# Weight-scale sums moved from the query projection into local attention, in an eight-core transformer layer

## The diff under test

All 128 jobs leave A1. Four are emitted after each of the 32 attention groups of A2 instead, after that point's `emit_group_fin`, and all their sums are on VectorE. The two buffers get fixed addresses that stay free through A2; an unused tile is dropped. Separately, 32 reductions of 128x4 elements, which stood behind B3, go into B3's last quarter, four after each row block.

```diff
-        swst = [ov.tensor(f"swst{i}", [128, 1024], F32, 0, 1) for i in range(2)]
+        swst = [ov.tensor("swst0", [128, 1024], F32, 0, 2, at=152736),
+                ov.tensor("swst1", [128, 1024], F32, 0, 2, at=131072)]
...
-            if idx % 2 == 0:
-                k.emit("scalar", lambda s, buf=buf, idx=idx: s.activation(
-                    swst[buf][:], swst[buf][:], AF.Abs,
-                    accum_out=swpart2[:, idx:idx + 1]),
-                    waits=[(s_sw[buf], ldv), (sse, sw_abs_prev[0])], inc=sse)
-                sw_guard[buf] = (sse, sse.n)
-                sw_abs_prev[0] = sse.n
-            else:
-                k.emit("vector", lambda v, buf=buf, idx=idx: v.reduce_sum(
...
+            k.emit("vector", lambda v, buf=buf, idx=idx: v.reduce_sum(
+                swpart2[:, idx:idx + 1], swst[buf][:], AX.X,
+                apply_absolute_value=True),
+                waits=[(s_sw[buf], ldv)], inc=vve)
+            sw_guard[buf] = (vve, vve.n)
...
         for oc in range(NCK):
             for lc in range(4):
-                for _ in range(2):
-                    if swq:
-                        emit_swjob2(swq.pop(0))
...
                         emit_group_fin(finq.pop(0))
                     att_t = tmm.n
                     gidx += 1
+                    for _ in range(4):
+                        if swq:
+                            emit_swjob2(swq.pop(0))
         while finq:
             emit_group_fin(finq.pop(0))
+        while swq:
+            emit_swjob2(swq.pop(0))
...
+                if ht == 3:
+                    v_emit(lambda v, ss=ss: v.reduce_sum(
+                        sr8[:, ss:ss + 1], pg1[:, ss * 4:(ss + 1) * 4],
+                        AX.X), waits=[(sse, last_s[0])])
...
-        fwts = [(sse, b3_sse)]
-        for ss in range(8):
-            v_emit(lambda v, ss=ss: v.reduce_sum(
-                sr8[:, ss:ss + 1], pg1[:, ss * 4:(ss + 1) * 4], AX.X),
-                waits=fwts if ss == 0 else ())
```

More of the change, by code:

```diff
@@ L369, in build_program @@
         vw = ov.tensor("vw", [128, NCK * 256], BF16, 2, 2)
-        expp = ov.tensor("expp", [128, 2 * 1024], BF16, 2, 2)
         expm = ov.tensor("expm", [128, 2 * 1024], BF16, 2, 2)
@@ L1005, in build_program @@
                     ALU.max))
+                if ht == 3:
+                    v_emit(lambda v, ss=ss: v.reduce_sum(
+                        sr8[:, ss:ss + 1], pg1[:, ss * 4:(ss + 1) * 4],
+                        AX.X), waits=[(sse, last_s[0])])
+                    v_emit(lambda v, ss=ss: v.reduce_sum(
+                        sr8[:, 24 + ss:25 + ss], qg1[:, ss * 4:(ss + 1) * 4],
+                        AX.X))
+                    v_emit(lambda v, ss=ss: v.tensor_reduce(
+                        ncol[:, ss:ss + 1], mng[:, ss * 4:(ss + 1) * 4],
+                        AX.X, ALU.min))
+                    v_emit(lambda v, ss=ss: v.tensor_reduce(
+                        sc3[:, ss:ss + 1], mxg[:, ss * 4:(ss + 1) * 4],
+                        AX.X, ALU.max))
             wo_t[buf] = tmm.n
```

## The program it belongs to

```python
# attention: 16 heads of 128, x is 4 x 2048 x 2048
q = x @ w_q.T; k = x @ w_k.T; v = x @ w_v.T
mem_out   = _retrieve(q, memories, memory_norms)       # 4 memories, elu(q)+1
local_out = _local_causal_attention(q, k, v)
out = (g * mem_out + (1.0 - g) * local_out) @ w_o.T
x = _layernorm(x + out)
# feed-forward with ternary weights
def _weight_quant(w):
    s = jnp.clip(jnp.mean(jnp.abs(w)), EPS, None)      # one scale for a whole matrix
    return jnp.clip(jnp.round(w / s), -1.0, 1.0) * s
h = _act_quant(x) @ _weight_quant(w_up).T              # row scale: max |x| over the row
h = jnp.square(jax.nn.relu(h))
x = _layernorm(x + _act_quant(h) @ _weight_quant(w_down).T)
```

## The kernel as it stood

| what | value |
|---|---|
| median time, two runs | 3152.04 us (3149.05 to 3155.04) |
| the profiled execution's own time | 3143.86 us |
| its span | 3142.3 us |
| TensorE matmul busy | 2286.3 us (73%) |
| VectorE busy | 1057.7 us (34%) |
| ScalarE busy | 765.0 us (24%) |
| chain of waits, its three largest shares | TensorE 57%, DMA 18%, VectorE 16% |
| loads of `swst` in that chain | 5% (`wdnT`) and 4% (`wupT`) |

### One profiled run, no edit

How to read it: one execution, slowest core, us unless ns; L and a number is a source line. 1 busy time by engine, 2 the same in 40 slices (tenths; PEclk the granted TensorE clock), 3 DMA queues, 4 the chain that set the end, 5 groups by cost and what they waited for, 6 DMA issues and landing times.

```text
span 3142.3 us, 37911 instructions; the slowest of 8 cores (3109.8 to 3142.3 us)
## 1 busy us (share of the span) xinstructions
PE 2286.3 (73%) x14858; PEld 1455.8 (46%) x14858; DVE 1057.7 (34%) x1329; ACT 765.0 (24%) x1328; POOL 287.8 (9%) x453
## 2 busy tenths in 40 slices
PE   0176775999999999992299999769245993355784
PEld 0022222553453454450288888524124883244673
DVE  0044443112102212216011111444534875655544
ACT  0022222323323322335011111013222223242221
POOL 4100002211220121100101100010000000000000
PEclk9989888999999999996599999769656996667887
DMA  8855555211221121100944844056201452102332
GB/s 125 124 180 174 179 176 147 27 14 14 27 26 12 18 28 14 14 1 0 107 55 57 103 57 55 1 88 137 71 0 56 133 162 77 57 1 81 112 104 108
DMA packets 194597, 229.58 MB, mean 73 GB/s; under 512 B 15091, under 2 KB 162548, under 8 KB 193396
## 3 DMA queue, kind: packets, MB, share of 16 engines
q0 software_dynamic: 134160, 109.10, 22.2%
q1 hardware_dynamic: 59108, 109.66, 11.5%
q10 hardware_dynamic: 1152, 8.39, 0.6%
HBM read 294.23 MB, written 8.39 MB: 96 GB/s over the span
## 4 chain that ended last, share of the span: by engine, by line
PE 57%; DMA 18%; DVE 16%; issue 4%; ACT 3%; POOL 2%; DVEq 1%; ACTq 0%; SPq 0%; POOLq 0%
PE ps_all L764 14%; PE ps_all L486 7%; PE ps_all L466 7%; PE ps_all L1310 5%; PE ps_all L1115 5%; DMA swst<-wdnT 5%; DMA swst<-wupT 4%; PE ps_all L535 4%; PE ps_all L530 4%; PE ps_all L976 3%; DVE swpart L309 2%; PE ps_all L553 2%; DVE wdb L1273 2%; DMA wfd<-wdnT 2%; DMA xTb<-xT 2%
## 5 line engine op out<-in xcount | busy, mean ns | idle before, releaser
L764 PE MATMUL ps_all<-membuf,sigT 128*128 128x256 bf16 x4096 | 449.6, 273 | 53.9 <-DMA membuf<-mem 53.9
L764 PEld LDWEIGHTS ps_all<-membuf,sigT 128*128 128x128 bf16 x4096 | 401.8, 98 | 101.5 <-issue 54.0
L325 PE MATMUL ps_all<-xTb,wqb 128*128 128x512 bf16 x1024 | 268.9, 424 | 245.7 <-DMA wqb<-wqT 146.3
L1310 PE MATMUL ps_all<-wdb,rtq 128*128 128x256 bf16 x2048 | 257.6, 294 | 92.6 <-DVE wdb L1273 53.7
L325 PEld LDWEIGHTS ps_all<-xTb,wqb 128*128 128x128 bf16 x1024 | 105.4, 107 | 408.7 <-issue 324.2
L1310 PEld LDWEIGHTS ps_all<-wdb,rtq 128*128 128x128 bf16 x2048 | 214.6, 105 | 135.5 <-issue 96.3
L1115 PE MATMUL ps_all<-wub,xqT 128*128 128x256 bf16 x2048 | 251.0, 289 | 24.8 <-DVE wub L1043 11.4
L486 PE MATMUL ps_all<-vw,xTb 128*128 128x256 bf16 x2048 | 234.8, 279 | 12.4 <-DVE lsT L434 12.4
L1115 PEld LDWEIGHTS ps_all<-wub,xqT 128*128 128x128 bf16 x2048 | 209.5, 103 | 65.1 <-issue 31.0
L466 PE MATMUL ps_all<-xTb,kw 128*128 128x512 bf16 x1024 | 224.3, 381 | 9.7 <-DMA kw<-wkT 9.7
L486 PEld LDWEIGHTS ps_all<-vw,xTb 128*128 128x128 bf16 x2048 | 204.9, 100 | 46.3 <-issue 18.0
(11 more groups left out here) (161 smaller groups left out, 2193.0 us busy)
## 6 DMA issues: line engine op xcount, KB each, us to landing
swst<-wupT SPq DMA_DIRECT2D x64, 512.0 KB, 4.6
swst<-wdnT SPq DMA_DIRECT2D x64, 512.0 KB, 4.5
membuf<-mem POOLq DMA_DIRECT2D x64, 512.0 KB, 17.7
wfs<-wupT POOLq DMA_DIRECT2D x16, 1024.0 KB, 6.7
wfs<-wupT SPq DMA_DIRECT2D x16, 1024.0 KB, 6.8
wfd<-wdnT SPq DMA_DIRECT2D x16, 1024.0 KB, 6.7
wfd<-wdnT POOLq DMA_DIRECT2D x16, 1024.0 KB, 6.6
xTb<-xT POOLq DMA_DIRECT2D x64, 128.0 KB, 9.2
```

The costliest lines, as they stand in the source:

```text
L325: k.emit("tensor", lambda t, oc=oc, lc=lc, dc=dc, bank=bank: t.matmul(ps[bank][:, 0:CH], wqb[:, dc * D + oc * 128: dc * D + (oc + 1) * 128 ...
L764: k.emit("tensor", lambda t, ss=ss, m=m, dc=dc, bank=bank, buf=buf: t.matmul(ps[bank][:, 0:256], sigT[:, dc * OWN + ss * 128: dc * OWN + ( ...
L1310: k.emit("tensor", lambda t, ss=ss, ic=ic, bank=bank, buf=buf: t.matmul(ps[bank][:, 0:256], rtq[:, qbase(ss) + ic * 128: qbase(ss) + ic * ...
```

## Forecast, written ahead of the run

The prediction took A1 to be bound by the weight-sum jobs' loads, not TensorE. 3152 - 150 + 40 + 8 - 8 = 3042 us, plus a few microseconds for smaller stalls, gave 3045 us, range 3005 to 3085 us.

## On the chip

Change in run time: -2.5%.

The changed kernel takes 3073.86 us (median of 11 runs) where the kernel before takes 3152.04 us. The ratio is 0.9747, with a 95% interval of 0.9722 to 0.9772: about 80 us, or 2.5%, are won. It is faster, as predicted, and lies within the range, 29 us above the predicted 3045 us.

A forecast was written before the change was run, and what follows sets the result against it.

The forecast's parts named there:

- A1 ends about 150 us earlier: In A1, without load waits the same matmuls would take 222 us instead of 374.7 us, ending about 150 us earlier.
- The reading that load, sum and next load follow one another: In A1, a buffer's load, its sum and the next load run in series, 5.86 us for each of 64 steps.
- TensorE's broadcast waits about 5 us once per head pair, 40 us in all: In A2, four jobs ahead of one group's reciprocal exceed its slack; TensorE waits about 5 us in each of eight pairs.
- the 8 to 9 us that were forecast: In A2, delay before the tight group's reciprocal: one 5.86 us round for two loads plus their sums.
- The last four jobs delay the end of A2 by about 8 us: At the end of A2, the last four jobs add about 8 us.
- 32 small reductions take 8.3 us and fit into VectorE's idle time in the output projection: Reductions taking 8.3 us before the feed-forward part fit into VectorE's idle time in B3; counted as 8 us saved.
- Far slower loads in A2 make it slower than before: In A2, second load rounds take three times as long; TensorE waits 240 us in all, about 3240 us; chance 0.02.

## Afterwards

### Why the prediction was right in its direction and 29 us too low

The main cause of the outcome is that A1, the query projection, no longer waits for the 64 MB of weights whose absolute values are summed: it went from 379.6 to 227.1 us on the core that was the slowest before. With the sums left in A1 but 126 of the 128 loads taken out, it took 228.2 us, so without the loads there is no such wait. Of the 152 us won, 83 us were lost again in local attention, most of them where four jobs stood ahead of a reciprocal that TensorE was waiting for.

- **A1 ends about 150 us earlier: right.** 152.5 us were measured. The reading that load, sum and next load follow one another was right in its total and rough in its parts: the loads alone, two in flight, took 5.1 us for each step's two (5.8 us with the sums, on the same core), and a step's matmuls take 3.47 us. So with the loads left in A1 and only the sums taken out, it still took 320 to 328 us, not the 222 us of its matmuls. More than two buffers were not tried.
- **TensorE's broadcast waits about 5 us once per head pair, 40 us in all: the mechanism was right, the term was mis-sized.** This is the step that failed. The four jobs delayed the reciprocal by 8.6 us, within the 8 to 9 us that were forecast. The slack was 2.9 us rather than about 4 (the scaled reciprocal ended at 741.3 us, the broadcast started at 744.2 us, and its copy, which the prediction read, comes 1.2 us later). So the wait was 5.8 us. Put at nothing, without a reason, was what follows the wait: over the next 20 us the granted clock was 0.78 on average instead of 1.00 (0.50, the 1.2 GHz level, for the first 8.7 us), and the same matmuls took 3.1 us longer. A pair cost about 9 us, and eight pairs some 70 us instead of 40. With the same 128 jobs placed where VectorE has tens of microseconds to spare, a pair fell from about 120 us to the old 112.35 us and the kernel to 2993 us, which shows that the order cost this time, and the loads' traffic did not. The trace of the kernel before held a warning: five of the six pairs from the second to the seventh took 112.3 us, with a fall of the clock after a wait of 1.77 us ahead of the V projection, and the one pair without the fall took 110.68 us.
- **The last four jobs delay the end of A2 by about 8 us: right.** TensorE's last wait there grew from 5.7 to 14.0 us.
- **A cost at A2's start: left out.** The first K projection began 6.4 us later behind the fence, and TensorE waited 16.2 us for its weights instead of 9.7 us, while the DMA engines moved 210 GB/s instead of 138. With the jobs placed elsewhere in A2 the wait was 16.6 us, and with all but the first two loads left out 11.4 us, so the loads beside the weights cost this.
- **32 small reductions take 8.3 us and fit into VectorE's idle time in the output projection: wrong.** Nothing was won: that stage and the small operations behind it took 161.9 us before and 162.2 us after. VectorE was idle there, but inside a loop: cast of x, TensorE's last matmul of a block, ScalarE's eviction, VectorE's minimum and maximum, next cast. The loop was as long as TensorE's 3.67 us a block, and with four reductions between the maximum and the cast it became 4.66 us. With the same reductions put behind the cast, a block took 3.66 us again and the stage 156.3 us.
- **Far slower loads in A2 make it slower than before: did not happen.** They landed in a median of 4.4 us, not later than in A1.

The sum as measured on that core: -6.8 for an earlier first matmul, -152.5 for A1, +83 for A2 and its two edges, about -2 for the rest (with nothing from the reductions, which had been forecast at -8), together -78 us. The forecast had -107. The earlier first matmul is luck: it is not shown to come from the change, and without it the miss would have been about 36 us.

### What to carry to other kernels

Work moved off one engine's critical stage must be placed by the slack of what stands behind it in the new queue, not by that queue's idle share: the same 128 jobs cost some 70 us of waits and clock ahead of a tight reciprocal and nothing ahead of a loose one. Idle time inside a dependency loop is usable only where the engine waits for the others, not between their result and the next thing that they wait for. When a forecast adds a wait of TensorE, price what follows it as well: here it added half as much again.

### What was not expected of the hardware

The clock's cost hardly shrank with the wait. In the pair shown, after 5.8 us of waiting the next 20.0 us ran at a granted clock of 0.78 and lost 3.1 us; with the loads of A2 taken out the wait was 1.7 us, and the next 20.6 us ran at 0.76 and lost 3.7 us. Over all eight pairs this stretch took 20.1 us and 19.8 us on average, against 17.0 us before the change. The Trainium skill, "TensorE: Matmul & The Clock Gate", Part 1 (The HAM clock gate), says that the array is throttled by default and that activity releases it; the trace agrees, with 2.04 us for a broadcast right after the wait and 1.12 us for the same one otherwise.

A short wait does not always bring such a fall. With the loads taken out, two of the eight pairs ran at 0.91 after the wait of 1.7 us, as the first pair of the kernel before did without a wait for VectorE. In the kernel before, TensorE waited 1.77 us for VectorE ahead of each V projection but the first; after six of these seven waits the clock fell (0.60 over the next 4.2 us after one of them), and after one it did not. After a wait of 1.68 us for ScalarE's exponentials in the first pair it stayed at 1.00 too. What decides this was not tried.

Two loads of 512 KB in flight, with no sums between them, landed in a median of 5.1 us instead of 4.4 us on core 2, while the DMA engines moved 199 GB/s over A1 instead of 174: about an eighth more bytes per microsecond.
